# The first expert mixture of a four-stage model: one expert at a time, against four experts packed in three row blocks

## The chip, the cores and the metric

The kernel runs on one core of one Trainium2 chip. The metric is the device time of one execution in microseconds (us), the median of several runs. The core's engines work from queues of their own: TensorE (PE in the profile, its weight loads PEld), VectorE (DVE), ScalarE (ACT), GpSimd (POOL) and SyncE (SP, which here only issues DMAs).

## The reference, cut to what matters

The model has four stages with a layer norm behind each: a state-space mixer, an expert mixture with 32 experts, a gated delta rule, and a second expert mixture. All numbers are float32. The change is in the first expert mixture alone, on 1024 tokens of 256 numbers:

```python
router_probs = softmax(x @ gate_weight.T)
router_top_value, router_indices = top_k(router_probs, 8)
routing_weights = router_top_value / sum(router_top_value)
...                                  # secondary experts 5..8 may be rerouted to a primary one, by a similarity matrix
combine = sum(one_hot(rerouted_indices, 32) * routing_weights[..., None], axis=1)     # [1024, 32]
def expert_step(y, params):          # for each of the 32 experts
    wgu, wd, cw = params             # [192, 256], [256, 96], [1024]
    g, u = split(x @ wgu.T, 2)
    h = silu(g) * u                  # [1024, 96]
    return y + h @ wd.T * cw[:, None]
```

Every expert is computed for every token, and the combine weight (zero for most pairs) scales its output. The stage's result is x plus y.

## The kernel before, in words

`rerouted_experts` is one block of five hand-written engine programs that meet at semaphores; each engine runs its own list in order. `mem.XT` holds the tokens transposed ([128, 2, 1024]), `mem.X` and `mem.R` hold them by rows; `bank` are the eight PSUM banks of [128, 512].

First comes the router. TensorE makes the logits (L763), VectorE the softmax, the top eight and a one-hot table `oh` (L835 to L855), TensorE transposes half of that table (L768) and multiplies it by a block-diagonal similarity matrix `bd` (L773), ScalarE copies both out of PSUM (L810, L813), and VectorE reroutes and builds the combine weights `cw` (L866 to L888).

Then a hardware loop runs over the 32 experts, two weight buffers in turn. For each expert and each half of 512 tokens TensorE computes gate and up (L788, four products of 512 columns a half, weights 96 wide), ScalarE the silu (L819), VectorE the product `hh` (L896). Then TensorE does the down products (L800, eight of 256 columns, contracting over 96 rows), and VectorE adds each result, scaled by the token's combine weight, to `mem.R` (L902, eight a turn). `mem.R` starts as a copy of `mem.X` (L826). SyncE refills a weight buffer when its expert's down products have begun (L735, L736).

A profile shows each float32 product of this stage as two records, so an expert is 16 records of L788 and 16 of L800. The block ends with a barrier, and a second small block clears the stage's 24 semaphores; then the next layer norm starts (L138). The stage ahead, the mixer, ends in the same way with 61 semaphores (its last VectorE instruction is L649).

Of the kernel before, what the change touches and what calls it, by code (L numbers as in the profile page):

```python
# [7 lines left out]

# [7 lines left out]
F32 = mybir.dt.float32  # L16
# [667 lines left out]
B_THRESHOLD = 0.5  # L684


def rerouted_experts(nc, mem, dram):

    with ExitStack() as ctx:
        def sb(n, shape, dt=F32):  # L690
# [28 lines left out]
        wgu = sb("wgu", [P, 2, KT, 2 * B_FF])  # L719
        wd = sb("wd", [B_FF, 2, DM])  # L720
        sg = sb("sg", [B_FF, 2, 512])
        hh = sb("hh", [B_FF, 2, 512])
        got_w = [sem(f"got_w{u}") for u in range(2)]
        got_d = [sem(f"got_d{u}") for u in range(2)]
        gu_ready, sg_ready, h_ready, y_ready, y_added = (
            sem(n) for n in ("gu_ready", "sg_ready", "h_ready", "y_ready", "y_added"))


        with nc.Block() as block:

            @block.sync
            def _(sp):
                sp.dma_start(gw[:], dram["b_gw"].rearrange("(k p) e -> p k e", p=P)).then_inc(got_gw, 16)
                def weights(e, u):
                    sp.dma_start(wgu[:, u, :, :], dram["b_wgu"][e]).then_inc(got_w[u], 16)  # L735
                    sp.dma_start(wd[:, u, :], dram["b_wd"][e]).then_inc(got_d[u], 16)  # L736

                weights(0, 0)
                weights(1, 1)
# [19 lines left out]
            def _(pe):  # L759
                pe.wait_ge(got_gw, 16)  # L760
                for i in range(TILES):
                    for k in range(KT):
                        last = nc.tensor.matmul(bank[0][:, i * B_E:(i + 1) * B_E], mem.XT[:, k, i * P:(i + 1) * P], gw[:, k, :],  # L763
                                                start=k == 0, stop=k == KT - 1)
                last.then_inc(logit, 1)
                pe.wait_ge(oh_ready, 1)
                for i in range(TILES):
                    last = nc.tensor.transpose(bank[1 + i // 4][:, (i % 4) * P:(i % 4 + 1) * P],  # L768
                                               oh4[:, i, B_PRIM:, :].rearrange("p k e -> p (k e)"), mem.ident)
                    last.then_inc(oht_psum, 1)  # L770
                for i in range(TILES):
                    pe.wait_ge(oht_ready, i // 4 + 1)
                    last = nc.tensor.matmul(bank[3 + i // 4][:, (i % 4) * P:(i % 4 + 1) * P], oht[:, i, :], bd[:], start=True, stop=True)  # L773
                    last.then_inc(rs_psum, 1)


                pe.wait_ge(rs_ready, 2)
                pe.sem_inc(y_ready, 1)
                with pe.Fori(0, B_E // 2) as j:
                    for u in range(2):  # L780
                        e = 2 * j + u
                        pe.wait_ge(got_w[u], 16 * j + 16)
                        for half in range(2):

                            pe.wait_ge(h_ready, 2 * e + 1)
                            for part in range(2):
                                for k in range(KT):
                                    last = nc.tensor.matmul(bank[2 * half + part][0:B_FF, :],  # L788
                                                            wgu[:, u, k, part * B_FF:(part + 1) * B_FF],
                                                            mem.XT[:, k, half * 512:half * 512 + 512],  # L790
                                                            start=k == 0, stop=k == KT - 1)
                            last.then_inc(gu_ready, 1)
                        pe.wait_ge(got_d[u], 16 * j + 16)
                        for n in range(4):
                            if n % 2 == 0:
                                pe.wait_ge(h_ready, 2 * e + n // 2 + 2)
                            pe.wait_ge(y_added, 4 * e + 1)
                            for q in range(2):
                                i = 2 * n + q
                                last = nc.tensor.matmul(bank[4 + n][:, q * DM:(q + 1) * DM],  # L800
                                                        hh[:, i // 4, (i % 4) * P:(i % 4 + 1) * P], wd[:, u, :], start=True, stop=True)
                            last.then_inc(y_ready, 1)

            @block.scalar
            def _(act):
                act.wait_ge(centred, 1)
                nc.scalar.activation(prob[:], prob[:], ACT.Exp).then_inc(expd, 1)
                for n in range(2):
                    act.wait_ge(oht_psum, 4 * n + 4)
# [12 lines left out]
            def _(dve):  # L822
# [16 lines left out]
                for s in range(B_SEC):  # L839
                    dve.wait_ge(got_bd[s], 16)  # L840
# [1237 lines left out]
```

## Time and profile before

| | us |
|---|---|
| median of 3 runs | 2352.11 |
| the runs | 2347.64, 2352.11, 2364.21 |
| the profiled execution, its own time | 2357.4 |
| its span, first to last instruction | 2355.6 |
| of that, from the mixture's first DMA (L733) to its last add (L902) | 371.8 |

The span is what the trace shows; the execution's own time lies 1.8 us around it. "Granted clock" or PEclk is the TensorE clock as a share of 2.4 GHz: 1.00 is 2.4 GHz, 0.50 is 1.2 GHz.

### The profile page before, as it was taken

How to read it: one execution, taken by the hardware profiler on the slowest of the kernel's cores; microseconds unless marked ns; L12 is line 12 of the kernel's file. 1: busy time of each engine (PE TensorE's matmuls, PEld its weight loads, DVE VectorE, ACT ScalarE, POOL GpSimd, SP SyncE). 2: the span in 40 equal slices, each digit the busy share in tenths (PEclk: the TensorE clock that was granted, in tenths of full speed). 3: DMA queues.
4: the chain of work that ended last, by engine and by line, in shares of the span. 5: the costliest groups of instructions: out<-in, count | busy, mean ns of one | idle time of the engine just before them, and what ended most of it. 6: DMA issues, size and time to landing. Idle time of an engine off the chain costs nothing. (4 is left out here: it accounts for less than half of the span.)

```text
span 2355.6 us, 69704 instructions
## 1 busy us (share of the span) xinstructions
PE 1938.4 (82%) x27964; PEld 1282.5 (54%) x28024; DVE 1428.0 (61%) x2983; ACT 996.0 (42%) x2623; POOL 538.3 (23%) x506
## 2 busy tenths in 40 slices
PE   7998399999748999999999999999999983465520
PEld 4444255555425676666666666767676763444410
DVE  5565644444446877776767767767678744544423
ACT  4444122222234655655555646555556531123310
POOL 3111000000001223232323323232323230222254
PEclk9999699999778999999999999999999995699965
DMA  5000000000100000000000000000000000355533
GB/s 123 1 1 1 11 25 30 30 27 29 52 9 13 12 21 13 22 13 23 12 22 13 22 13 22 22 13 12 22 22 3 12 2 19 92 158 166 164 98 90
DMA packets 65047, 85.56 MB, mean 36 GB/s; under 512 B 18027, under 2 KB 53468, under 8 KB 64700
## 3 DMA queue, kind: packets, MB, share of 16 engines
q1 hardware_dynamic: 58044, 63.86, 9.3%
q0 software_dynamic: 6144, 16.79, 2.4%
q8 instruction: 215, 3.52, 0.6%
q14 instruction: 84, 0.69, 0.1%
q10 hardware_dynamic: 560, 0.71, 0.1%
HBM read 70.05 MB, written 11.27 MB: 35 GB/s over the span
## 5 line engine op out<-in xcount | busy, mean ns | idle before, releaser
L1280 DVE SCALAR_TENSOR_TENSOR c_cv<-bank,c_cw,c_cv 128x510 f32<-128x510 f32 (+2 forms) x384 | 285.0, 742 | 27.4 <-ACT c_cv L1233 22.9
L1205 PE MATMUL bank<-XT,c_wq 128*128 128x512 f32 x512 | 258.7, 641 | 39.1 <-DVE c_cv L1280 20.9
L788 PE MATMUL bank<-XT,b_wgu 128*96 128x512 f32 x512 | 225.1, 592 | 1.1 <-ACT b_rs L813 1.1
L1607 POOL TENSOR_TENSOR R<-R,c_rp 128x512 f32<-128x512 f32 x64 | 81.3, 1271 | 454.7 <-ACT c_rp L1576 454.7
L1205 PEld LDWEIGHTS bank<-XT,c_wq 128*128 128x128 f32 x512 | 95.6, 202 | 132.2 <-issue 103.9
L1233 ACT ACTIVATE c_cv<-bank,c_cw 128x512 f32<-128x512 f32 x128 | 87.5, 683 | 185.9 <-PE bank L1205 185.8
L896 DVE TENSOR_TENSOR b_hh<-b_sg,bank 96x512 f32<-96x512 f32 x64 | 43.6, 683 | 180.8 <-ACT b_sg L819 180.4
L788 PEld LDWEIGHTS bank<-XT,b_wgu 128*96 128x96 f32 x512 | 83.3, 163 | 123.1 <-issue 120.6
L819 ACT ACTIVATE b_sg<-bank 96x512 f32<-96x512 f32 x64 | 38.0, 593 | 227.7 <-PE bank L788 227.7
L800 PE MATMUL bank<-b_wd,b_hh 96*128 96x256 f32 x512 | 117.8, 383 | 14.4 <-DVE b_hh L896 14.4
L1549 PE MATMUL bank<-c_wo,c_gt 128*128 128x256 f32 x512 | 126.2, 391 | 1.3 <-DVE c_gt L1590 1.3
L1597 POOL TENSOR_TENSOR c_ors<-c_om,c_pows 128x8 f32<-128x8 f32 x32 | 52.5, 1639 | 307.8 <-DVE c_om L1582 307.8
L800 PEld LDWEIGHTS bank<-b_wd,b_hh 96*128 96x128 f32 x512 | 97.8, 192 | 43.9 <-issue 30.9
L1535 PE MATMUL bank<-XT,c_wz 128*128 128x512 f32 x256 | 120.7, 615 | 0.0
L1331 PEld LDWEIGHTS bank<-c_inv,c_up 32*32 32x32 f32 x8192 | 83.3, 106 | 60.7 <-issue 57.0
L1895 POOL DMA_INDIRECT d_xe<-x,d_who x64 | 64.6, 1009 | 202.4 <-PE bank L1914 105.1
L1348 PEld LDWEIGHTS bank<-c_tb,c_nb 32*32 32x32 f32 x8192 | 85.3, 106 | 46.8 <-issue 46.7
L1348 PE MATMUL bank<-c_tb,c_nb 32*32 32x32 f32 x8192 | 101.7, 195 | 8.3 <-issue 4.2
L1907 PE MATMUL bank<-d_tid,d_slot 128*128 128x2 bf16 x512 | 22.7, 165 | 101.4 <-DVE d_slot L1969 101.4
L1549 PEld LDWEIGHTS bank<-c_wo,c_gt 128*128 128x128 f32 x512 | 96.9, 194 | 15.4 <-DVE c_gt L1590 1.5
L661 DVE TENSOR_TENSOR a_wt<-bank,a_gt 128x512 f32<-128x512 f32 x128 | 84.6, 687 | 33.7 <-ACT bank L501 33.2
L902 DVE SCALAR_TENSOR_TENSOR R<-bank,b_cw,R 128x256 f32<-128x256 f32 x256 | 103.2, 472 | 2.7 <-PE bank L800 2.6
(333 smaller groups left out, 4231.3 us busy)
## 6 DMA issues: line engine op xcount, KB each, us to landing
d_wgu<-in_d_wgu SPq DMA_DIRECT2D x64, 192.0 KB, 2.4
c_wq<-in_c_wq SPq DMA_DIRECT2D x16, 512.0 KB, 4.3
ye<-d_ye SPq DMA_DIRECT2D x64, 128.0 KB, 1.7
b_wgu<-in_b_wgu SPq DMA_DIRECT2D x32, 192.0 KB, 2.4
d_wd<-in_d_wd SPq DMA_DIRECT2D x64, 96.0 KB, 2.1
c_wz<-in_c_wz SPq DMA_DIRECT2D x16, 256.0 KB, 2.7
c_wo<-in_c_wo SPq DMA_DIRECT2D x16, 256.0 KB, 2.8
b_wd<-in_b_wd SPq DMA_DIRECT2D x32, 96.0 KB, 2.1
```

The costliest lines, as they stand in the source:

```text
L661: nc.vector.tensor_tensor(wt[:, at % A_RING, :, :], four(bank[at % A_RING][:]), gt[:, i, :].unsqueeze(1).to_broadcast([P, 4, P]), ALU.mult ...
L788: last = nc.tensor.matmul(bank[2 * half + part][0:B_FF, :], wgu[:, u, k, part * B_FF:(part + 1) * B_FF], mem.XT[:, k, half * 512:half * 51 ...
L800: last = nc.tensor.matmul(bank[4 + n][:, q * DM:(q + 1) * DM], hh[:, i // 4, (i % 4) * P:(i % 4 + 1) * P], wd[:, u, :], start=True, stop=True)
L902: last = nc.vector.scalar_tensor_tensor(out=mem.R[:, i, :], in0=bank[4 + n][:, q * DM:(q + 1) * DM], scalar=cw[:, i, bass.ds(e, 1)], in1=m ...
L1205: last = nc.tensor.matmul(b[:], wq[:, s, k, ct * P:(ct + 1) * P], mem.XT[:, k, p * 512:p * 512 + 512], start=k == 0, stop=k == KT - 1)
L1233: nc.scalar.activation(cv[:, ct, :], b[:], ACT.Copy, scale=cw[:, s, ct, C_TAPS - 1:C_TAPS]).then_inc(tap0, 1)
L1280: nc.vector.scalar_tensor_tensor(out=acc[:, :, back:], in0=src[:, :, 0:SEQ - back], scalar=cw[:, s, ct, w:w + 1], in1=acc[:, :, back:], op ...
L1331: last = nc.tensor.matmul(A[x, bcol(q)], up[x, p, q, x], inv[x, p, q, :], start=True, stop=True)
L1348: last = nc.tensor.matmul(B[x, bcol(q)], nb[x, p, q, :], tb[x, p, q, :], start=True, stop=True)
L1535: last = nc.tensor.matmul(b[:], wz[:, s, k, tile(r)], mem.XT[:, k, p * 512:p * 512 + 512], start=k == 0, stop=k == KT - 1)
L1549: last = nc.tensor.matmul(b[:, q * 256:(q + 1) * 256], gt_[:, r, tile(a)], wo[:, s, r, :], start=r == 0, stop=r == C_R - 1)
L1607: nc.gpsimd.tensor_tensor(r, r, rp[:, n, :], ALU.add).then_inc(added, 1)
```

## The change

Four experts have 4 x 96 = 384 rows, which are three blocks of 128. The host lays the weights out so: `b_wgu` by group of four experts, `b_wd` likewise. There are 8 groups and two halves of 512 tokens, so 16 units (half, group) of 3 blocks, 48 blocks in all. The weights of all 8 groups have buffers of their own, and SyncE issues their loads one behind the other at the start. A block is four gate and up products; the result `hh` has 128 full rows. The down products now give the model dimension by rows and tokens by columns, and are summed in PSUM over all 24 blocks of a half (banks 4 and 5, then 6 and 7). At the end of a half the sum is copied out, transposed back and added to `mem.X` (L894, L826, L921 of the changed kernel).

The combine weights can no longer be applied behind the down product. They are transposed, stored to DRAM (`cw_t`), and loaded back so that each row of a block holds its expert's weights of the 512 tokens (`cwb`, six loads a unit, each a broadcast of one 2 KB row to 32, 64 or 96 partitions, three units ahead). GpSimd multiplies them into `hh` before the down products, which run five units behind gate and up. The router's instructions are laid between the first blocks on each engine. The number of the stage's semaphores goes from 24 to 47.

```diff
@@ SyncE
-                with sp.Fori(0, B_E // 2 - 1) as j:
-                    for u in range(2):
-                        sp.wait_ge(y_ready, 8 * j + 4 * u + 5)
-                        weights(2 * j + u + 2, u)
+                for g in range(B_GROUPS):
+                    if g:
+                        sp.dma_start(wgu[:, g], dram["b_wgu"][g]).then_inc(got_w[g], 16)
+                    sp.dma_start(wd[:, g], dram["b_wd"][g]).then_inc(got_d[g], 16)
+                sp.wait_ge(cwt_ready, 2)
+                sp.dma_start(dram["cw_t"], cwt[:]).then_inc(cwt_out, 16)
+                sp.wait_ge(cwt_out, 16)
+                for u, (h, g) in enumerate(UNITS):
+                    until(sp, h_ready, B_BLK * (u - B_CW + 1))
+                    for b in range(B_BLK):
+                        for e, r0, r1 in packed_pieces(b):
+                            row = dram["cw_t"][B_GROUP * g + e:B_GROUP * g + e + 1, tokens(h)]
+                            sp.dma_start(cwb[r0:r1, u % B_CW, b, :], row.to_broadcast([r1 - r0, 512])).then_inc(got_cwb[u % B_CW], 16)
@@ GpSimd
+                for u in range(N_UNIT):
+                    pieces = sum(len(packed_pieces(b)) for b in range(B_BLK))
+                    pool.wait_ge(got_cwb[u % B_CW], 16 * pieces * (u // B_CW + 1))
+                    for b in range(B_BLK):
+                        pool.wait_ge(t_ready, B_BLK * u + b + 1)
+                        t = hh[:, u % B_SLOTS, b, :]
+                        nc.gpsimd.tensor_tensor(t, t, cwb[:, u % B_CW, b, :], ALU.mult).then_inc(h_ready, 1)
@@ TensorE
+                def gate_up(u, b):
+                    (h, g), n = UNITS[u], B_BLK * u + b
+                    if b == 0 and h == 0:
+                        pe.wait_ge(got_w[g], 16)
+                    until(pe, t_ready, n - 1)
+                    for part, ready in enumerate((g_ready, u_ready)):
+                        for k in range(KT):
+                            last = nc.tensor.matmul(bank[2 * (n % 2) + part][:], wgu[:, g, k, part, b, :], mem.XT[:, k, tokens(h)],
+                                                    start=k == 0, stop=k == KT - 1)
+                        last.then_inc(ready, 1)
+                def down(u):
...
+                    for b in range(B_BLK):
+                        pe.wait_ge(h_ready, B_BLK * u + b + 1)
+                        for m in range(KT):
+                            last = nc.tensor.matmul(bank[4 + 2 * h + m][:], wd[:, g, b, m * P:(m + 1) * P], hh[:, u % B_SLOTS, b, :],
+                                                    start=g == 0 and b == 0, stop=g == B_GROUPS - 1 and b == B_BLK - 1)
+                    last.then_inc(d_done, 1)
...
+                after = {2: router_transposes, 4: router_similar, 13: router_turned}
+                for u in range(N_UNIT + B_BEHIND):
+                    if u < N_UNIT:
+                        for b in range(B_BLK):
+                            gate_up(u, b)
+                            if B_BLK * u + b in after:
+                                after[B_BLK * u + b]()
+                    if u == B_GROUPS + B_BEHIND:
+                        back(0)
+                    if u >= B_BEHIND:
+                        down(u - B_BEHIND)
+                back(1)
@@ VectorE
-                        nc.vector.tensor_tensor(hh[:, half, :], sg[:, half, :], bank[2 * half + 1][0:B_FF, :], ALU.mult).then_inc(h_ready, 1)
...
-                                last = nc.vector.scalar_tensor_tensor(out=mem.R[:, i, :], in0=bank[4 + n][:, q * DM:(q + 1) * DM],
-                                                                  scalar=cw[:, i, bass.ds(e, 1)], in1=mem.R[:, i, :],
-                                                                  op0=ALU.mult, op1=ALU.add)
+                def gated(count=1):
+                    for n in itertools.islice(mults, count):
+                        u, b = n // B_BLK, n % B_BLK
+                        dve.wait_ge(sg_ready, n + 1)
+                        dve.wait_ge(u_ready, n + 1)
+                        until(dve, d_done, u - B_SLOTS + 1)
+                        nc.vector.tensor_tensor(hh[:, u % B_SLOTS, b, :], sg[:, n % 2, :], bank[2 * (n % 2) + 1][:], ALU.mult).then_inc(t_ready, 1)
```

TensorE's order in the router, before (`b_oh` is the one-hot table, `b_oht` its transposed copy, L788 gate and up, L800 down):

```order
L763 MATMUL bank0<-b_gw,XT 128x32 [waits b_got_gw]
L763 MATMUL bank0<-b_gw,XT 128x32 x15
L768 MATMUL bank1<-masks,b_oh 128x128 [waits b_oh_ready]
L768 MATMUL bank1<-masks,b_oh 128x128 x3
L768 MATMUL bank2<-masks,b_oh 128x128 x4
L773 MATMUL bank3<-b_bd,b_oht 128x128 [waits b_oht_ready] x4
L773 MATMUL bank4<-b_bd,b_oht 128x128 [waits b_oht_ready] x4
L779 UNCONDITIONAL_BRANCH [waits b_rs_ready]
```

And the same place after, from the second block on (L806 is gate and up, L833 the transposes, L840 the similarity product):

```order
L806 MATMUL bank3<-XT,b_wgu 128x512 x2
L806 MATMUL bank0<-XT,b_wgu 128x512 [waits b_t_ready]
L806 MATMUL bank0<-XT,b_wgu 128x512
L806 MATMUL bank1<-XT,b_wgu 128x512 x2
L833 MATMUL bank6<-masks,b_oh 128x128 [waits b_oh_ready]
L833 MATMUL bank6<-masks,b_oh 128x128 x3
L833 MATMUL bank7<-masks,b_oh 128x128 x4
L806 MATMUL bank2<-XT,b_wgu 128x512 [waits b_t_ready,b_got_w1]
L806 MATMUL bank2<-XT,b_wgu 128x512
L806 MATMUL bank3<-XT,b_wgu 128x512 x2
```

The router's transposes stand behind the third block of gate and up, where before no expert product was issued until both of the router's TensorE steps were done.

TensorE's order where the down products begin, after (L846 turns the combine weights, L817 is down; between these two pieces stand the blocks 15 to 17 of L806, in the same pattern):

```order
L806 MATMUL bank3<-XT,b_wgu 128x512 x2
L846 MATMUL bank6<-masks,b_cw 32x128 [waits b_cw_made]
L846 MATMUL bank6<-masks,b_cw 32x128 x3
L846 MATMUL bank7<-masks,b_cw 32x128 x4
L806 MATMUL bank0<-XT,b_wgu 128x512 [waits b_t_ready]
...
L817 MATMUL bank4<-b_hh,b_wd 128x512 [waits b_h_ready,b_got_d0]
L817 MATMUL bank5<-b_hh,b_wd 128x512
L817 MATMUL bank4<-b_hh,b_wd 128x512 [waits b_h_ready]
```

The combine weights must be there 14 blocks in, and GpSimd's first product 18 blocks in; before, the first down product stood behind the first expert's gate and up.

## Rows read from the trace of the kernel before

**Rows 1.** The page, part 1: busy time of each engine over the span.
```profile
PE 1938.4 (82%) x27964; PEld 1282.5 (54%) x28024; DVE 1428.0 (61%) x2983; ACT 996.0 (42%) x2623; POOL 538.3 (23%) x506
```

**Rows 2.** Windows of the mixture: length, busy time PE, PEld, DVE, ACT, POOL, clock, DMA share, GB/s.
```profile
256.00:259.50 3.50, 3.44 (x17) 3.30 (x16) 0.03 (x1) 0.00 (x0) 0.00 (x0) 0.50 0.00 0
...
400.00:450.00 50.00, 50.00 (x158) 27.54 (x157) 21.85 (x50) 12.35 (x15) 0.00 (x0) 1.00 0.10 30
```

**Rows 3.** Waits from 303 to 622 us: who waited for whom, total us, times, longest.
```profile
ACT b_sg L819 <- PE bank L788: 221.9, 62, 7.3
DVE b_hh L896 <- ACT b_sg L819: 180.4, 62, 3.2
```

**Rows 4.** Timeline of one expert: start us, us, engine, line, operation, shapes, count.
```profile
404.33 7.03 PE L788 MATMUL bank<-XT,b_wgu 128*96 128x512 f32 x16
...
411.19 3.62 PE L800 MATMUL bank<-b_wd,b_hh 96*128 96x256 f32 x16
...
414.65 7.03 PE L788 MATMUL bank<-XT,b_wgu 128*96 128x512 f32 x16
```

**Rows 5.** Timeline of the router; in brackets the engine's idle time before, and its releaser.
```profile
252.40 7.04 PE L763 MATMUL bank<-b_gw,XT 128*128 128x32 f32 x32 [3.60 <-DMA b_gw<-in_b_gw]
...
267.94 1.97 PE L768 MATMUL bank<-masks,b_oh 128*128 128x128 f32 x8 [8.51 <-DVE b_oh L855]
...
269.73 3.23 PE L773 MATMUL bank<-b_bd,b_oht 128*128 128x128 f32 x16
...
274.08 7.10 PE L788 MATMUL bank<-XT,b_wgu 128*96 128x512 f32 x16 [1.12 <-ACT b_rs L813]
...
290.46 4.00 DVE L888 TENSOR_REDUCE b_cw<-b_oh 128x32 f32<-128x256 f32 x8
...
295.61 4.56 PE L800 MATMUL bank<-b_wd,b_hh 96*128 96x256 f32 x11 [14.43 <-DVE b_hh L896]
```

**Rows 6.** Timeline at the ends of the mixer and of the mixture, VectorE.
```profile
235.24 0.48 DVE L649 SCALAR_TENSOR_TENSOR R<-bank,a_rstd,X 128x256 f32<-128x256 f32 x1 [0.66 <-POOL a_rstd L542]
240.54 2.71 DVE L138 BATCH_NORM_STATS2 ln_a_stats<-R 128x6 f32<-128x256 f32 x8 [4.82 <-PEq L92]
...
619.09 3.22 DVE L902 SCALAR_TENSOR_TENSOR R<-bank,b_cw,R 128x256 f32<-128x256 f32 x8
...
624.44 2.71 DVE L138 BATCH_NORM_STATS2 ln_b_stats<-R 128x6 f32<-128x256 f32 x8 [2.13 <-PEq L92]
```

**Rows 7.** A full-width weight load in the mixer (timeline), and two windows where expert products restart.
```profile
17.66 0.19 PEld L334 LDWEIGHTS bank<-XT,a_win 128*128 128x128 f32 x1 [0.24 <-issue]
...
298.60:299.60 1.00, 1.00 (x4) 0.76 (x4) 0.15 (x2) 0.00 (x0) 0.00 (x0) 0.53 0.00 0
299.60:300.60 1.00, 1.00 (x6) 0.90 (x5) 0.88 (x3) 0.00 (x0) 0.00 (x0) 1.00 0.00 0
```

**Rows 8.** GpSimd's products and adds of 128x512: ns min/median/max; the second row from the page.
```profile
L1405 POOL TENSOR_TENSOR c_pm<-c_ex,c_gr x64: 1262/1444/1452, 695.7 to 1892.9; 128x512 f32<-128x512 f32 x64
...
L1607 POOL TENSOR_TENSOR R<-R,c_rp 128x512 f32<-128x512 f32 x64 | 81.3, 1271 | 454.7 <-ACT c_rp L1576 454.7
```

**Rows 9.** DMA issues (KB each, us to landing), one issue's own time, and a window at the kernel's start.
```profile
c_wq<-in_c_wq SPq DMA_DIRECT2D x16, 512.0 KB, 4.3
ye<-d_ye SPq DMA_DIRECT2D x64, 128.0 KB, 1.7
...
c_rows<-in_c_dt_bias SPq DMA_DIRECT2D x1, 16.0 KB, 3.5
...
635.67 0.42 SPq L1033 DMA_DIRECT2D c_rows<-in_c_A_log  x1
...
7.00:10.00 3.00, 3.00 (x15) 3.00 (x15) 0.00 (x0) 0.26 (x1) 3.00 (x2) 1.00 0.91 310
```

**Rows 10.** A VectorE product of 128x512 with one PSUM operand, and a ScalarE copy of 128x512.
```profile
L661 DVE TENSOR_TENSOR a_wt<-bank,a_gt 128x512 f32<-128x512 f32 x128 | 84.6, 687 | 33.7 <-ACT bank L501 33.2
...
633.06 0.59 ACT L159 COPY XT<-bank 128x512 f32<-128x512 f32 x1 [0.27 <-PE bank L170]
```

More of the change, by code:

```diff
@@ L9 @@
+import itertools
 from contextlib import ExitStack
@@ L684, with packed_pieces @@
 B_THRESHOLD = 0.5
+B_GROUP = 4
+B_GROUPS = B_E // B_GROUP
+B_BLK = B_GROUP * B_FF // P
+B_BEHIND = 5
+B_SLOTS = B_BEHIND + 2
+B_CW = 3
+def packed_pieces(block):
+    out, row = [], block * P
+    while row < (block + 1) * P:
+        e = row // B_FF
+        end = min((e + 1) * B_FF, (block + 1) * P)
+        out.append((e, row - block * P, end - block * P))
+        row = end
+    return out
 def rerouted_experts(nc, mem, dram):
@@ new lines, in back @@
+                def back(h):
+                    pe.wait_ge(yc_ready, 2 * h + 2)
+                    for q in range(2):
+                        for s in range(2):
+                            for m in range(KT):
+                                last = nc.tensor.transpose(bank[4 + 2 * h + q][:, s * DM + m * P:s * DM + (m + 1) * P],
+                                                           yc[:, m, (2 * q + s) * P:(2 * q + s + 1) * P], mem.ident)
+                        last.then_inc(yt_psum, 1)
@@ new lines, in router_transposes, with router_similar @@
+                def router_transposes():
+                    pe.wait_ge(oh_ready, 1)
+                    for i in range(TILES):
+                        last = nc.tensor.transpose(bank[6 + i // 4][:, (i % 4) * P:(i % 4 + 1) * P],
+                                                   oh4[:, i, B_PRIM:, :].rearrange("p k e -> p (k e)"), mem.ident)
+                        last.then_inc(oht_psum, 1)
+                def router_similar():
+                    for i in range(TILES):
+                        pe.wait_ge(oht_ready, i // 4 + 1)
+                        last = nc.tensor.matmul(bank[4 + i // 4][:, (i % 4) * P:(i % 4 + 1) * P], oht[:, i, :], bd[:], start=True, stop=True)
+                        last.then_inc(rs_psum, 1)
@@ L760, in _, with router_turned @@
+                def router_turned():
+                    pe.wait_ge(cw_made, 1)
+                    for i in range(TILES):
+                        last = nc.tensor.transpose(bank[6 + i // 4][0:B_E, (i % 4) * P:(i % 4 + 1) * P], cw[:, i, :], mem.ident)
+                        last.then_inc(cwt_psum, 1)
                 pe.wait_ge(got_gw, 16)
@@ L771, in _ @@
[L771 to L802, printed above, removed]
@@ L804, in _, with silu, take_transposes @@
+                back(1)
             @block.scalar
             def _(act):
+                def silu(n):
+                    act.wait_ge(g_ready, n + 1)
+                    until(act, t_ready, n - 1)
+                    nc.scalar.activation(sg[:, n % 2, :], bank[2 * (n % 2)][:], ACT.Silu).then_inc(sg_ready, 1)
+                def take_transposes():
+                    for n in range(2):
+                        act.wait_ge(oht_psum, 4 * n + 4)
+                        nc.scalar.copy(oht[:, 4 * n:4 * n + 4, :], bank[6 + n][:].rearrange("p (q t) -> p q t", q=4)).then_inc(oht_ready, 1)
@@ L821, in _ @@
+                for n in range(B_BLK * N_UNIT):
+                    silu(n)
+                    if n in after:
+                        after[n]()
+                take_down(1)
             @block.vector
             def _(dve):
-                dve.sem_inc(h_ready, 1)
-                dve.sem_inc(y_added, 1)
-                step.inc(nc.vector.tensor_copy(mem.R[:], mem.X[:]))
+                mults = iter(range(B_BLK * N_UNIT))
+                def gated(count=1):
[5 more added lines that the diff above has]
+                        nc.vector.tensor_tensor(hh[:, u % B_SLOTS, b, :], sg[:, n % 2, :], bank[2 * (n % 2) + 1][:], ALU.mult).then_inc(t_ready, 1)
@@ L827, in _, with add_residual @@
+                def add_residual(h):
+                    for q in range(2):
+                        dve.wait_ge(yt_psum, 2 * h + q + 1)
+                        i = 4 * h + 2 * q
+                        nc.vector.tensor_tensor(mem.R[:, i:i + 2, :].rearrange("p i d -> p (i d)"), bank[4 + 2 * h + q][:],
+                                                mem.X[:, i:i + 2, :].rearrange("p i d -> p (i d)"), ALU.add).then_inc(r_ready, 1)
                 wide = lambda ap, n: ap.unsqueeze(2).to_broadcast([P, ap.shape[1], n])
```

114 lines of the change are left out of this document (63 added, 51 removed).

## The prediction, made before the changed kernel ran

> **What bounds the kernel now.** The page's busy shares come first: TensorE is busy 82% of the span, no other engine more than 61% [rows 1]. That is a mean over four stages, so the second view is the windows of the mixture alone. From 400 to 450 us TensorE is busy 50.00 of 50.00 us at granted clock 1.00 (2.4 GHz), VectorE 21.85, ScalarE 12.35, GpSimd nothing [rows 2]. Being busy does not yet mean that it sets the pace, so the third view is the waits: ScalarE waits 221.9 us for TensorE's gate and up products, VectorE 180.4 us for ScalarE, and PE itself is listed only as the one that others wait for [rows 3]. The fourth is the timeline of one expert: L788 starts at 404.33, L800 at 411.19, the next L788 at 414.65 [rows 4]. A period is 10.32 us; 16 records of 512 columns take 6.86, which is 0.429 each, and 16 of 256 columns take 3.46, or 0.216. Time goes by columns streamed, and there is no gap. So in the expert loop only fewer streamed columns, or a faster clock, can save time.
>
> The fifth view is the timeline of the router, which is the other part of the stage. The logits end at 259.44 (252.40 + 7.04); the first expert product starts at 274.08; its 16 records are done at about 281.2, and the first down product comes only at 295.61, after 14.43 us in which TensorE waits for VectorE's `hh`, which stands behind the combine weights (done at 290.46 + 4.00 = 294.46) [rows 5]. So 14.6 us before the first product and 14.4 behind it, 29 us, are router time that TensorE spends mostly idle. The last add ends at 619.09 + 3.22 = 622.31 [rows 6].
>
> I count from the end of the logits, because up to there both kernels do the same on TensorE: before, 622.31 - 259.44 = 362.9 us.
>
> **The change part by part.**
>
> *Products.* A block has 4 products of 512 columns, 48 blocks make 192; the down products are 2 a block, 96 in all. Together 288 products, or 576 records of 512 columns. The weights are now 128 wide and not 96. The mixer has records of this width: a weight load takes 0.19 us with 0.24 us of idle time before it, start to start 0.43, the same spacing as here [rows 4, 7]. So 576 x 0.429 = 247.0 us, where the loop before takes 32 x 10.32 = 330.2. This is the largest term, -83 us, and the surest: the packing fills rows that were streamed past before.
>
> *Router steps that stay on TensorE.* Three sets in the stream: 8 transposes, the similarity products, 8 transposes of the combine weights; and 8 transposes when the first half goes back. Before, the first set took 1.97 and the second 3.23 us at the low clock [rows 5]; in a stream at 2.4 GHz I take half: 1.0 + 1.6 + 1.0 + 1.0 = 4.6. The upper end is the low-clock price, 9.2, the lower end is half of 4.6.
>
> *The clock.* The logits leave TensorE at 0.50 [rows 2], and the first block now follows them at once. At the other restart of this stage the clock stays near 0.50 from 295.61 until 299.6 [rows 5, 7]: 4 us, of which half is lost. I take 2.0, with 0 and 3 as ends.
>
> *The tail.* Behind the last down product come two ScalarE copies (0.59 each [rows 10]), 8 transposes (1.0) and two VectorE adds of 128x512 (0.69 each [rows 10]); with 0.2 us at the handovers 4.1 us.
>
> *Semaphores.* From VectorE's last instruction to the next layer norm it is 4.82 us behind the mixer with 61 semaphores, and 2.13 behind the mixture with 24 [rows 6]. (4.82 - 2.13) / 37 = 0.073 each; 23 more cost 1.7 us. Below, 0.
>
> The sum from 259.44: 247.0 + 4.6 + 2.0 + 4.1 = 257.7, then 1.7 more; 362.9 - 257.7 - 1.7 = 103.5 us saved. This holds if TensorE waits for nobody else, and that has to be gone through.
>
> *The first block's weights.* 786 KB now come behind the small gate weight. 512 KB landed in 4.3 us [rows 9], so these take between 4.3 and 6.6 after their issue near 251: 255 to 258, before 259.4. The similarity matrix is queued behind them; its three VectorE steps come to about 259 and delay nothing by more than 1 us.
>
> *VectorE in the router.* It works in order, so a product of `hh` stands behind router steps, and TensorE may be two blocks ahead of it. A block takes TensorE 8 x 0.429 = 3.43 us. VectorE's router takes 35.0 us from the logits to the combine weights, its waits included (294.46 - 259.44), and 12 products are laid between, 12 x 0.69 = 8.3 [rows 10]: 43.3, so 302.7 if it waits for nothing. But its twelfth product needs 12 blocks: 259.44 + 12 x 3.43 + 2.0 + 2.6 = 305.2, then 0.7, then the 4.0 of L888: 309.9. TensorE wants the weights after 14 blocks, 259.44 + 48.0 + 4.6 = 312.1. So TensorE paces the router, with 2.2 us to spare.
>
> *The way of the combine weights.* Transposed at 313.1, copied out by ScalarE (two copies, behind one silu) at 314.5, stored: 128 KB landed in 1.7 us [rows 9], so about 316.7 with the semaphore. Then the six loads of the first unit, 0.42 us an issue [rows 9], 2.6 in all, and landing within 3.5 (the slowest broadcast here [rows 9]): 322.8. GpSimd's product of 128x512 takes 1.27 to 1.45 [rows 8]: 324.2. TensorE wants it after 18 blocks, at 259.44 + 61.7 + 5.6 = 326.8. Spare: 2.6 us.
>
> By the Trainium skill ("SBUF — State Buffer", the section on Door 1, the DMA port swizzle) a transfer onto 64 partitions reaches no more ports than one onto 32, and two transfers onto different halves run one after the other; its figure is 196 GB/s for 64 partitions. An estimate by that page: a unit's 786 KB then take 4.0 us and not the 2.6 in which the loads are issued, which would use up 1.4 of the 2.6 us spare. By the rule, then, the sum stays and the first rival below comes nearer; no row here shows a load onto 64 partitions alone.
>
> *Steady state.* A unit takes TensorE 3 x 3.43 + 5.15 = 15.4 us. VectorE has 3 x 0.69, ScalarE as much, GpSimd 3 x 1.45 = 4.4 at the most, SyncE 6 x 0.42. Nothing comes near 15.4. The 256 scaled adds that VectorE had are gone. If GpSimd's product took three times as long, TensorE would still hide it.
>
> **From the sum to a time.** The profiled execution took 2357.4 us: 2357.4 - 103.5 = 2253.9. It lies 5.3 above the median of the runs, and the median would go to 2248.6. I forecast 2250.
>
> **Rivals.**
>
> *1. The factors come late, and TensorE waits once at its first down product.* For it: all 9.4 MB of weights are now queued at once ahead of the store of `cw_t`. At 512 KB in 4.3 us, 122 GB/s [rows 9], they would take 77 us, until 328; the store would land at 330 instead of 316.7, and the wait is 13.3 - 2.6 = 10.7: 2261. Against it: with several loads in flight the kernel's start moves 310 GB/s [rows 9], by which the weights are in by 282. 12%.
>
> *2. The router is not hidden: the change does not do what it says.* VectorE's in-order list makes blocks wait for router steps and router steps for blocks, and the 29 us stay. 2250 + 29 = 2279. For it: the spare above is 2.2 us, small, and the chain has 35 us of steps that each wait for the one before. Against it: between two blocks VectorE has at most 4.0 us of router work at one place (L888), and TensorE may run two blocks ahead. 5%.
>
> *3. Slower: the broadcast loads set the pace.* There are 96, and each reads one 2 KB row 32 to 96 times. If they go one at a time at the 3.5 us of the slowest broadcast in the trace [rows 9], a unit takes 21 us and not 15.4: the last lands at 316.7 + 16 x 21 = 652.7, and with GpSimd 1.3, down 5.1, the tail 4.1 and the semaphores 1.7 the stage ends at 664.9, 42.6 later than before: 2395. It decides from (622.3 - 12.2 - 316.7) / 96 = 3.06 us a load. Against it: those 3.5 us are mostly the way of a single 16 KB load that others ran beside, and here up to three units are in flight. 5%, of which 2% near no change.
>
> **How the numbers follow.** The forecast's case has 78%; its own range is 2238 to 2264: below, no loss to the clock (-2), cheaper transposes (-2.3), no price for semaphores (-1.7), and 4.5 that the fastest run lies under the median; above, the low-clock price of the transposes (+4.6), 1 more for the clock, and the 5.3 of the profiled execution over the median, with a few us for what the earlier start shifts in the stages behind. The range for 8 in 10 takes in rival 1 and goes up to nearly all of rival 2: 2236 to 2276. Faster by over 1% (23.5 us, about what a measurement of this kernel can tell from no change) means under 2328.6; the forecast and rivals 1 and 2 all are: 95%. Within 1%: 2%. Slower: 3%.
>
> **What would show it.** In the changed profile: 16 records of L806 in 6.86 us; TensorE busy without a gap from about 252 to 513, at clock 1.00 from about 263 on; the factors done near 310 and the first L817 near 327; VectorE's last add near 517, GpSimd busy 61 to 70 us. A wait of TensorE for `b_h_ready` at the first down product shows rival 1; for `b_t_ready` or `b_cw_made` rival 2; at each unit's down products rival 3. Product records spaced wider than 0.429 us would break the main term.

## The result: 2241.65 us, inside the forecast range, and the profile after

| | before | after |
|---|---|---|
| median, us | 2350.62 (2347.64 to 2364.21) | 2241.65 (2236.6 to 2265.95) |
| ratio, 95% interval | | 0.9546 [0.9468, 0.9624] |
| profiled execution, own time | 2357.4 | 2242.45 |

Four runs of each kernel stand here, three of them of before those shown ahead. Forecast were 2250 us and a range of 2236 to 2276. A run over 1.5% above the fastest of its kernel is left out of the medians and ratios given from here on. The saving is 109 us by the medians, 115 by the two profiles. The stage's own part of it is smaller and steadier, and that is what the forecast's sum was about. It is read between two instructions that no change touches, VectorE's first one in the layer norm ahead of the mixture and the first in the layer norm behind it: 624.44 - 240.54 = 383.9 us before [rows 6], 521.33 - 241.11 = 280.2 after. Where the other 11 us come from is the matter of the experiment that runs the same two kernels again.

The page of the changed kernel, part 1 (beside [rows 1]): over the whole span TensorE has 74 us less work, VectorE 114 less, GpSimd 62 more.

```profile
PE 1864.6 (83%) x27600; PEld 1209.7 (54%) x27600; DVE 1313.6 (59%) x2714; ACT 950.1 (42%) x2582; POOL 600.1 (27%) x554
```

Windows of the changed kernel (columns as in [rows 2]):

```profile
264.00:266.00 2.00, 2.00 (x4) 0.73 (x4) 1.28 (x15) 0.59 (x1) 0.00 (x0) 0.60 1.04 421
...
400.00:450.00 50.00, 50.00 (x118) 22.20 (x117) 6.89 (x10) 7.05 (x12) 12.93 (x11) 1.00 0.14 48
```

From 400 to 450 us TensorE is as full as before and at the same clock. VectorE fell from 21.85 to 6.89 us, ScalarE from 12.35 to 7.05, and neither paid anything, because neither set the pace. The first blocks run at half clock (0.50 from 262 to 264 us) until between 264 and 266 us.

Timeline of TensorE, changed kernel (beside [rows 4, 5]):

```profile
253.34 7.04 PE L852 MATMUL bank<-b_gw,XT 128*128 128x32 f32 x32 [3.65 <-DMA b_gw<-in_b_gw]
260.19 13.22 PE L806 MATMUL bank<-XT,b_wgu 128*128 128x512 f32 x24
273.25 1.04 PE L833 MATMUL bank<-masks,b_oh 128*128 128x128 f32 x8
274.13 7.03 PE L806 MATMUL bank<-XT,b_wgu 128*128 128x512 f32 x16
281.00 1.95 PE L840 MATMUL bank<-b_bd,b_oht 128*128 128x128 f32 x16
282.78 31.07 PE L806 MATMUL bank<-XT,b_wgu 128*128 128x512 f32 x72
313.68 1.04 PE L846 MATMUL bank<-masks,b_cw 128*32 128x128 f32 x8
314.56 13.90 PE L806 MATMUL bank<-XT,b_wgu 128*128 128x512 f32 x32
```

No row from the second on has a bracket, so TensorE had no idle time between them. Start to start, 16 records take 6.87 us (274.13 to 281.00), 0.429 each. The router's three sets take 0.88, 1.78 and 0.88 us of the stream.

The way of the combine weights, all engines, changed kernel (beside [rows 5]):

```profile
307.72 4.13 DVE L994 TENSOR_REDUCE b_cw<-b_oh 128x32 f32<-128x256 f32 x8
...
313.26 0.10 PEld L846 LDWEIGHTS bank<-masks,b_cw 128*32 128x32 f32 x1 [0.24 <-issue]
...
314.32 1.05 ACT L888 COPY b_cwt<-bank 32x512 f32<-32x512 f32 x2 [1.56 <-PE bank L846]
315.40 0.33 SPq L775 DMA_DIRECT2D cw_t<-b_cwt  x1
317.96 17.21 SPq L782 DMA_DIRECT2D b_cwb<-cw_t  x31
323.79 12.29 POOL L795 TENSOR_TENSOR b_hh<-b_hh,b_cwb 128x512 f32<-128x512 f32 x10 [72.07 <-DMA b_cwb<-cw_t]
...
328.29 5.31 PE L817 MATMUL bank<-b_hh,b_wd 128*128 128x512 f32 x12
```

The combine weights are done at 311.85, 1.4 us ahead of 313.26, where TensorE loads them for their transposes; GpSimd's first product (1.27 us of the ten) ends at 325.06, 2.8 us ahead of the weight load at 327.87 for the first L817. Forecast were spares of 2.2 and 2.6.

The end of the stage, changed kernel (beside [rows 6]):

```profile
509.42 5.31 PE L817 MATMUL bank<-b_hh,b_wd 128*128 128x512 f32 x12
...
514.77 1.07 ACT L894 COPY b_yc<-bank 128x512 f32<-128x512 f32 x2 [32.02 <-PE bank L817]
...
515.89 1.09 PE L826 MATMUL bank<-masks,b_yc 128*128 128x128 f32 x8 [1.16 <-ACT b_yc L894]
516.59 1.29 DVE L921 TENSOR_TENSOR R<-bank,X 128x512 f32<-128x512 f32 x2 [31.98 <-PE bank L826]
...
521.33 2.71 DVE L139 BATCH_NORM_STATS2 ln_b_stats<-R 128x6 f32<-128x256 f32 x8 [3.45 <-PEq L93]
```

The last add ends at 517.88, 257.5 us after the logits; the sum said 257.7.

Waits of the changed kernel from 255 to 518 us (beside [rows 3]):

```profile
ACT b_sg L873 <- PE bank L806: 174.9, 48, 8.9
DVE b_hh L915 <- PE bank L806: 152.3, 43, 7.9
...
PE bank L826 <- ACT b_yc L894: 1.2, 1, 1.2
```

The largest waits are for TensorE. Its products wait once, the 1.2 us at the end; PE has no row for a wait on GpSimd's factors or on a router step. One row names GpSimd as the releaser of a weight load of L817, for 0.2 us; that is the 0.24 us that stands before almost every weight load here, so it is no delay.

### The profile page after: what moved, and what is told of

Read it like the earlier page. It is cut to its first block and busy times, and to the rows that moved or that the text cites. A ratio compares the mean times of both kernels' runs of the same rounds, so it can differ in the third digit from the quotient of the medians.

```text
span 2240.7 us, 67686 instructions
## 1 busy us (share of the span) xinstructions
PE 1864.6 (83%) x27600; PEld 1209.7 (54%) x27600; DVE 1313.6 (59%) x2714; ACT 950.1 (42%) x2582; POOL 600.1 (27%) x554
## 5 line engine op out<-in xcount | busy, mean ns | idle before, releaser
L806 PE MATMUL bank<-XT,b_wgu 128*128 128x512 f32 x384 | 169.8, 600 | 0.0
L915 DVE TENSOR_TENSOR b_hh<-b_sg,bank 128x512 f32<-128x512 f32 x48 | 33.0, 688 | 159.9 <-PE bank L806 152.3
L806 PEld LDWEIGHTS bank<-XT,b_wgu 128*128 128x128 f32 x384 | 73.7, 193 | 91.6 <-issue 91.6
L795 POOL TENSOR_TENSOR b_hh<-b_hh,b_cwb 128x512 f32<-128x512 f32 x48 | 59.9, 1266 | 174.3 <-DVE b_hh L915 102.3
L1642 PEld LDWEIGHTS bank<-c_wo,c_gt 128*128 128x128 f32 x512 | 96.8, 194 | 15.4 <-DVE c_gt L1683 1.5
L873 ACT ACTIVATE b_sg<-bank 128x512 f32<-128x512 f32 x48 | 28.7, 597 | 174.9 <-PE bank L806 174.9
L502 ACT ACTIVATE bank<-bank 128x512 f32<-128x512 f32 x128 | 72.6, 582 | 62.3 <-PE bank L372 62.3
L1424 PE MATMUL bank<-c_inv,c_up 32*32 32x32 f32 x8192 | 97.1, 194 | 1.3 <-DVE c_inv L1540 0.7
```

Of the source, the lines that this page charges most:

```text
L502: nc.scalar.activation(bank[at % A_RING][:], bank[at % A_RING][:], ACT.Exp).then_inc(e_ready, 1)
L806: last = nc.tensor.matmul(bank[2 * (n % 2) + part][:], wgu[:, g, k, part, b, :], mem.XT[:, k, tokens(h)], start=k == 0, stop=k == KT - 1)
L1424: last = nc.tensor.matmul(A[x, bcol(q)], up[x, p, q, x], inv[x, p, q, :], start=True, stop=True)
L1642: last = nc.tensor.matmul(b[:, q * 256:(q + 1) * 256], gt_[:, r, tile(a)], wo[:, s, r, :], start=r == 0, stop=r == C_R - 1)
```

## The experiments

In the table and below, "stage" is the time from the first layer norm instruction ahead of the mixture to the first one behind it. The changed kernel was profiled four times: 280.2, 278.7, 279.7, 278.7, mean 279.3. The kernel before three times: 383.9, 385.0, 385.0, mean 384.6.

### The router ahead of the products

```diff
-                after = {2: router_transposes, 4: router_similar, 13: router_turned}
+                after = {}
+                router_transposes()
+                router_similar()
+                router_turned()
```

The same on ScalarE, and VectorE's `gated()` calls inside the router go behind it.

> The changed kernel with the whole router ahead of the first expert product on every engine. Counted from the end of the logits to the mixture's last add (257.5 us in the changed kernel). Theory (laying the router beside the products is worth its own length): the combine weights come 35 us after the logits, their transposes take 2 us more at the low clock, then 576 records at 0.429 us = 247, 2 us for the clock and 3.4 for the tail: about 290, so 32 us more than the changed kernel, about 2274 us in all. Rival (the packing alone made the gain, and the interleaved router only waits elsewhere): within 5 us of 257.5. A gain of the changed kernel's router between 5 and 25 us would say that part of it was not hidden.

Measured: stage 311.6 (572.70 - 261.13), 32.2 more than the changed kernel's mean; 2285.24 us, 0.9669 [0.9588, 0.975] of before. TensorE's timeline of this kernel:

```profile
272.97 7.03 PE L852 MATMUL bank<-b_gw,XT 128*128 128x32 f32 x32 [3.64 <-DMA b_gw<-in_b_gw]
287.50 1.97 PE L833 MATMUL bank<-masks,b_oh 128*128 128x128 f32 x8 [7.50 <-DVE b_oh L958]
289.29 3.67 PE L840 MATMUL bank<-b_bd,b_oht 128*128 128x128 f32 x16
...
314.07 1.89 PE L846 MATMUL bank<-masks,b_cw 128*32 128x128 f32 x8 [21.11 <-DVE b_cw L991]
```

The two waits, 7.5 and 21.1 us, are the router's own VectorE time, now bare: 28.6. The other 3.6 are the three router sets on TensorE, which take 7.1 us here, at a granted clock near 0.50 (0.52 from 287 to 293 us), and 3.5 in the changed kernel. The theory holds: hiding the router is worth 32 us.

### Blocks of 96 rows, all else as changed

```diff
-B_BLK = B_GROUP * B_FF // P
-B_BEHIND = 5
-B_SLOTS = B_BEHIND + 2
+B_BLK = B_GROUP
+B_BEHIND = 4
+B_SLOTS = B_BEHIND + 1
-        wgu = sb("wgu", [P, B_GROUPS, KT, 2, B_BLK, P])
+        wgu = sb("wgu", [P, B_GROUPS, KT, 2, B_BLK, B_FF])
```

`wd`, `sg`, `hh` and `cwb` get 96 rows likewise, and a block's weights are one expert's. The down products run four units behind in place of five.

> The changed kernel with four blocks of 96 rows a group in place of three of 128, all else of the change kept (weights loaded at once, sum in PSUM, combine weights on GpSimd, router beside the products; down products four units behind in place of five, for room). Theory (time goes by columns streamed): 64 blocks of 12 records are 768 records x 0.429 = 329.5 us against 247.1, so 82 us more than the changed kernel, the last add 340 us after the logits, about 2324 us in all, with each record still 0.429 us apart. Rival (the gain came from freeing VectorE and the per-expert handovers, not from the rows): under 20 us more than the changed kernel.

Measured: stage 361.0 (616.74 - 255.74), 81.7 more than the changed kernel; 2336.64 us, 0.9907 [0.9864, 0.9949] of before. Two rows of TensorE's timeline here:

```profile
451.11 7.03 PE L811 MATMUL bank<-b_hh,b_wd 96*128 96x512 f32 x16
457.98 13.90 PE L800 MATMUL bank<-XT,b_wgu 128*96 128x512 f32 x32
```

A unit is 48 records, again 0.429 apart (451.11 to 457.98 is 16 of them), where the packed unit has 36. Time goes by records streamed, the same at 96 and at 128 rows. Packing is worth 82 us, and without it the rest of the change still saves 384.6 - 361.0 = 23.6.

The two parts add to 113.9 us where the change saved 105.3 (384.6 - 279.3). The missing 8.6 are no mystery in size: before, one expert's 6.9 us of products already lay beside the router, and the added semaphores cost 1.3. This attribution is argued from rows, not tried.

### GpSimd's product three times

```diff
+                        for _ in range(2):
+                            spared.inc(nc.gpsimd.tensor_tensor(spare[:], t, cwb[:, u % B_CW, b, :], ALU.mult))
+                            spared.wait(pool)
                         nc.gpsimd.tensor_tensor(t, t, cwb[:, u % B_CW, b, :], ALU.mult).then_inc(h_ready, 1)
```

> GpSimd makes each product with the combine weights three times (twice into a spare tile, with a wait between). Theory, as the prediction said of the steady state: 9 x 1.27 = 11.4 us a unit, and about 12 with the waits, against TensorE's 15.4, so only the first unit's down products wait, some 1 to 5 us in all; from the second unit on TensorE has no gap, and VectorE's product stays at 0.69 us. Rival (GpSimd and VectorE hinder each other at the memory, so the product is not free): VectorE's product or GpSimd's gets slower by over a third, a unit goes over 15.4 us and the stage is longer by 16 times the excess, 20 us or more.

Measured: stage 283.4 (536.68 - 253.27), 4.1 more than the changed kernel's mean. TensorE's timeline and windows of this kernel, at the first down products:

```profile
339.19 1.96 PE L821 MATMUL bank<-b_hh,b_wd 128*128 128x512 f32 x4
343.01 3.37 PE L821 MATMUL bank<-b_hh,b_wd 128*128 128x512 f32 x4 [1.87 <-POOL b_hh L799]
346.92 1.98 PE L821 MATMUL bank<-b_hh,b_wd 128*128 128x512 f32 x4 [0.54 <-POOL b_hh L799]
348.74 10.46 PE L810 MATMUL bank<-XT,b_wgu 128*128 128x512 f32 x24
```

```profile
343.00:345.00 2.00, 1.99 (x3) 0.97 (x4) 0.00 (x0) 0.00 (x0) 1.92 (x2) 0.62 0.00 0
345.00:347.00 2.00, 1.46 (x3) 0.08 (x1) 0.00 (x0) 0.00 (x0) 1.92 (x3) 0.53 0.00 0
```

The first unit waits 1.87 and 0.54 us; from 348.74 on there is no gap, and VectorE's product keeps its 0.687 us (33.0 us for 48). The claim that a threefold product is hidden holds for the steady state and fails by two short waits at the start. Behind them the granted clock was 0.62 and 0.53, and four records took 3.37 us instead of 1.96. Together that is 3.8 of the 4.1 us.

### One broadcast load at a time

```diff
                             sp.dma_start(cwb[r0:r1, u % B_CW, b, :], row.to_broadcast([r1 - r0, 512])).then_inc(got_cwb[u % B_CW], 16)
+                            landed += 16
+                            sp.wait_ge(got_cwb[u % B_CW], landed)
```

> SyncE waits for each of the 96 broadcast loads before it issues the next. Theory (only the loads in flight together keep them off the path; a unit pays for 6 x 2.57 us at most): at 0.44 us an issue and the shortest landing of 2.4 us a load takes about 2.9, a unit 17.5 instead of 15.4, the last lands near 318 + 16 x 17.5 = 598, and the last add comes near 608, 90 us later than in the changed kernel; at the 3.5 us of the prediction's slower rival 662. Rival (landing is short by itself and only long in company): under 2.5 us a load, a unit stays under 15.4, and only the first unit is late: 5 to 12 us in all.

Measured: stage 331.7 (589.40 - 257.71), 52.4 more than the changed kernel. The loads, with median times to landing, and SyncE's last stretch of issues here:

```profile
b_cwb<-cw_t SPq DMA_DIRECT2D x32, 192.0 KB, 2.6
b_cwb<-cw_t SPq DMA_DIRECT2D x32, 128.0 KB, 2.8
```

```profile
506.96 64.90 SPq L783 DMA_DIRECT2D b_cwb<-cw_t  x27
```

```profile
351.39 8.25 PE L820 MATMUL bank<-b_hh,b_wd 128*128 128x512 f32 x12 [6.34 <-POOL b_hh L798]
...
515.58 5.42 PE L820 MATMUL bank<-b_hh,b_wd 128*128 128x512 f32 x12 [0.55 <-POOL b_hh L798]
530.67 7.38 PE L820 MATMUL bank<-b_hh,b_wd 128*128 128x512 f32 x12 [9.67 <-POOL b_hh L798]
...
575.77 7.02 PE L820 MATMUL bank<-b_hh,b_wd 128*128 128x512 f32 x12 [7.32 <-POOL b_hh L798]
```

27 issues span 64.9 us, 2.5 us a load with all that lies between (26 intervals): the theory's 2.9 was too dear and the rival's price nearly right. But the rival's conclusion was wrong. A unit's loads take 15.0 us, hardly less than TensorE's 15.4, so they never get ahead; GpSimd waits for them at each of the 16 units (waits of this kernel from 320 to 590 us):

```profile
POOL b_hh L798 <- DMA b_cwb<-cw_t: 250.5, 16, 81.7
```

In the middle TensorE has work of its own beside that and waits for nobody. The last five units have only down products left, 5.15 us each, and there the loads set the pace: from 515.58 to 575.77 four units take 60.2 us in place of 20.6, which is 39.6. The first unit adds 9.3 (6.34 of waiting, and 8.25 us for 12 records that take 5.31 at full clock), the last one's low clock 1.7 (7.02 - 5.31), the 0.55 comes on top: 51.1, and by the first profile of the changed kernel the stage grew by 51.5. Loads that just keep up with a unit of average length set the pace at the drained end, which needs a unit in a third of that time.

### Products that only keep TensorE busy

```diff
+                    if name == "ln_a":
+                        for _ in range(3):
+                            nc.tensor.matmul(mem.bank[7][:], mem.ident, mem.XT[:, 0, 0:512], start=True, stop=True)
...
+                for _ in range(2):
+                    nc.tensor.matmul(bank[7][:], mem.ident, mem.XT[:, 0, 0:512], start=True, stop=True)
                 pe.wait_ge(got_gw, 16)
```

> Five products without use on TensorE (a 128x512 product with the unit matrix, into a bank that nobody reads): three at the start of the layer norm ahead of the mixture, two while the gate weights are awaited. Theory (the logits' 7.04 us and the first block's loss of 2.8 us are the price of a low clock that follows TensorE's idle time): the logits end 2 to 3.5 us sooner after their start, the first blocks lose under 1 us, and from the layer norm's first instruction to the mixture's last add the changed kernel's 276.8 us become 271 to 274. Rival (the clock at this place does not follow from TensorE's own idle time): the logits stay at 7.0, and the two products that stand ahead of them make the stage 0 to 1 us longer.

Measured: to the last add 271.6 us (523.61 + 1.29 - 253.35), stage 275.0 against 279.3; 2235.62 us against 2247.84 for the changed kernel timed beside it. Their ratios to before, 0.9478 [0.9436, 0.9521] and 0.9551 [0.9495, 0.9607], overlap, so the whole time alone does not show it. TensorE's timeline:

```profile
253.35 5.15 PE L168 MATMUL bank<-XT,masks 128*128 128x512 f32 x6 [6.16 <-PEq L93]
...
262.74 1.95 PE L853 MATMUL bank<-XT,masks 128*128 128x512 f32 x4 [1.79 <-PEq L93]
264.60 3.76 PE L857 MATMUL bank<-b_gw,XT 128*128 128x32 f32 x32
268.20 12.24 PE L809 MATMUL bank<-XT,b_wgu 128*128 128x512 f32 x24
```

The logits take 3.76 us instead of 7.04, so their time was the clock's. The first 24 records still take 12.24 and not 10.46, where the theory said that they lose under 1 us, and a window of this kernel shows why:

```profile
269.00:271.00 2.00, 2.00 (x4) 0.86 (x3) 1.42 (x5) 0.58 (x2) 0.00 (x0) 0.50 0.96 366
```

The clock fell once more behind the logits.

### 37 semaphores more

```diff
+        idle = [sem(f"idle{k}") for k in range(37)]
```

> 37 semaphores that nobody uses are added to the mixture's stage, 84 in place of 47. Theory (each semaphore is one clear at the stage's end, 0.073 us): the gap ahead of the next layer norm's first instruction goes from 3.45 to 6.2 us. By the change's own difference, 1.32 us for 23 or 0.057 each, 5.6. Rival (the gap is the two barriers and the rest is chance): it stays within 0.3 of 3.45.

```profile
522.18 2.71 DVE L139 BATCH_NORM_STATS2 ln_b_stats<-R 128x6 f32<-128x256 f32 x8 [5.56 <-PEq L93]
```

That row, VectorE's timeline of this kernel, shows a gap of 5.56 us against 3.45. (5.56 - 3.45) / 37 is 0.057 us each, the change's own 1.32 / 23, and not the forecast's 0.073 from the mixer's end.

### The same two kernels again: where the other 11 us are

> The changed kernel once more, unaltered. Theory (12.9 us of the profile-to-profile difference lie in the gated delta stage, whose code is the same, and are the granted clock of that run, not the change): from the layer norm behind the mixture to the next one the time is anywhere from 1322 to 1336 us, going with the granted clock in the stage's first 130 us, while from the layer norm ahead of the mixture to the one behind it the 280.2 us return within 0.5. Rival (the earlier end of the mixture shortens the next stage): that stage takes 1323 within 2 us again.

> The kernel before, unaltered, on the same chip as the two runs of the changed kernel of this series. From the layer norm behind the mixture to the next one it took 1335.8 us in the first profile, the changed kernel 1322.9 and 1323.1. Theory (that difference is the chip or the run, not the change): here the kernel before and the changed kernel lie within 5 us of each other in this stage. Rival (the change shortens the stage behind it): the kernel before takes 10 us or more longer there than the changed kernel, in both pairs. From the layer norm ahead of the mixture to the one behind it: 383.9 within 1.

> The changed kernel on the same chip. Theory and rival as for the kernel before: the gated delta stage within 5 us of the kernel before's by the theory, 10 us or more shorter by the rival. From the layer norm ahead of the mixture to the one behind it 278.7 to 280.2 us, the two values had so far.

> The kernel before once more on the same chip, so that the spread between two runs of one kernel stands beside the difference between the two kernels. Theory: the two runs of the kernel before differ in the gated delta stage by about as much as they differ from the changed kernel. Rival: they agree within 3 us and lie 10 us above the changed kernel.

> The changed kernel a second time on the same chip, as the pair to the other run of the kernel before: by the theory the four stage times mix, by the rival the two of the changed kernel lie 10 us below the two of the kernel before.

Nothing is edited here. First VectorE instruction of the three layer norms in each profile, us:

| kernel | ahead of the mixture | behind it | behind the delta stage | mixture | delta stage |
|---|---|---|---|---|---|
| before, first profile | 240.54 | 624.44 | 1960.18 | 383.9 | 1335.7 |
| after, first profile | 241.11 | 521.33 | 1844.21 | 280.2 | 1322.9 |
| changed again | 241.49 | 520.23 | 1843.35 | 278.7 | 1323.1 |
| before, one chip | 241.12 | 626.14 | 1956.04 | 385.0 | 1329.9 |
| changed, that chip | 278.47 | 558.20 | 1888.80 | 279.7 | 1330.6 |
| before, that chip | 240.65 | 625.69 | 1953.55 | 385.0 | 1327.9 |
| changed, that chip | 241.30 | 519.96 | 1848.57 | 278.7 | 1328.6 |

The first repeat, alone, spoke for the rival (1323.1), and the bound of 0.5 us for the mixture was too tight (1.5). The four profiles on one chip settle it: the delta stage takes 1329.9 and 1327.9 us in the kernel before, 1330.6 and 1328.6 in the changed one. The 12.9 us of the first two profiles are not the change. Over all profiles of the changed kernel and its variants this stage, whose code is the same in all of them, takes from 1320.4 us (in the experiment below) to 1336.4 (with the router ahead). The first theory's other half, that it goes with the granted clock of its first 130 us, does not hold: that is 0.72 both in the run with 1322.9 us and in the one with 1336.4. What lengthens the stage stays open. The mixer, too, which nobody touched, ended 37 us later in one run, an execution of 2285.07 us, and 12 to 22 later in six runs of variants; TensorE's clock there was 0.50 from 100 to 150 us in the run with 37, and 1.00 in the run with 241.30. The row is of the first of the two:

```profile
100.00:150.00 50.00, 47.75 (x253) 19.63 (x250) 16.19 (x27) 13.93 (x26) 3.77 (x4) 0.50 0.00 1
```

Why the clock differs between runs of one kernel stays open.

### Warm products and a shorter end

```diff
-        got_w, got_d = ([sem(f"{n}{g}") for g in range(B_GROUPS)] for n in ("got_w", "got_d"))
+        got_w = [sem(f"got_w{g}") for g in range(B_GROUPS)]
+        got_d = [sem("got_d0")] + got_w[1:]
...
+                dve.wait_ge(d_done, N_UNIT)
+                dve.wait_ge(yt_psum, 2)
+                nc.vector.tensor_copy(yc[:, 1, :], bank[7][:]).then_inc(yc_ready, 1)
                 add_residual(1)
```

> The warm products of the earlier run, with two small cuts at the end of the stage: a group's two weight loads count on one semaphore from the second group on (7 semaphores fewer, at the measured 0.057 us each 0.4), and VectorE makes one of the last two copies out of PSUM beside ScalarE's (0.5). Theory: from the layer norm ahead of the mixture to the one behind it 275.0 us become 274.1, the gap ahead of the layer norm goes from 3.45 to 3.05, and the time of both kernels is beaten: about 2236 against the changed kernel's 2242 to 2254, which the whole time can hardly show. Rival (the 275.0 of one profile was chance, since the changed kernel alone went from 278.7 to 280.2): 277 or more.

```profile
274.43 4.39 PE L858 MATMUL bank<-b_gw,XT 128*128 128x32 f32 x32
278.63 13.30 PE L810 MATMUL bank<-XT,b_wgu 128*128 128x512 f32 x24
...
534.03 1.09 PE L830 MATMUL bank<-masks,b_yc 128*128 128x128 f32 x8 [0.78 <-DVE b_yc L1007]
...
539.06 2.71 DVE L139 BATCH_NORM_STATS2 ln_b_stats<-R 128x6 f32<-128x256 f32 x8 [3.05 <-PEq L93]
```

The gap is 3.05, as worked out, and TensorE waits 0.78 instead of 1.16 us for the copies, 0.38 of the 0.5. But the stage took 275.8 and not 274.1: this time the first 24 records took 13.30 us instead of 12.24 and the logits 4.39 instead of 3.76, 1.7 together. The median is 2244.62 us, 0.9504 [0.9457, 0.9552] of before. Against the mean of the changed kernel the warm products shortened the stage by 4.3 us, and here by 2.7 beside the 0.8 of the two cuts; in the whole time a gain over the changed kernel is not shown.

## Why the prediction was right, point by point

*Products, 247.0.* Right to the record: 0.429 us start to start at 128 rows. The 96-row kernel shows that this term is the packing, 82 us.

*Router steps on TensorE, 4.6.* 0.88 + 1.78 + 0.88 and 0.88 for the transposes back: 4.4. Half of the low-clock price came near.

*The clock, 2.0.* Mis-sized within its ends: the first 24 records took 13.22 us instead of 10.46, so 2.8; in the repeat 11.94, so 1.5. The size changes from run to run.

*The tail, 4.1.* From the last record's place in the stream (509.42 + 12 x 0.429 = 514.57) to 517.88 it is 3.3. The sum put all 8 transposes ahead of the adds; the first add starts at 516.59, 0.4 us before the last transpose ends. The rest is in copies, adds and handovers that were each a little shorter than assumed.

*Semaphores, 1.7.* 1.32, at 0.057 each. The price was taken from another stage's end, and the experiment with 37 more shows that it was too high.

*The sum.* 257.5 us were measured where 257.7 stood. That it came within 0.2 is partly luck: the clock was put 0.8 too low, the tail 0.8 and the router steps 0.2 too high. The main term, the products, owes nothing to that.

*The router hidden, rival 2.* It did not come. Every step came ahead of TensorE's weight load for it: the one-hot table by 3.0 us, its transposed copies by 5.6, the combine weights by 1.4, less than the 2.2 forecast. Taking the cover away cost 32 us, near the 29 of that rival's price.

*The factors late, rival 1.* It needed weights at 122 GB/s. The whole 9.4 MB were in by about 277, where the forecast's own side of the argument said 282:

```profile
256.00:275.00 19.00, 19.00 (x56) 11.07 (x56) 10.15 (x41) 4.56 (x7) 0.00 (x0) 0.75 1.02 414
275.00:280.00 5.00, 5.00 (x13) 2.27 (x12) 0.73 (x2) 1.12 (x2) 0.00 (x0) 1.00 0.38 150
```

*The loads set the pace, rival 3.* Its formula was sound and its price too high. Even one at a time a load takes 2.5 us, under the 3.06 from which it would decide, and that kernel's stage is still 53 us shorter than before (384.6 - 331.7). The 3.5 us were also not the slowest broadcast in the trace of the kernel before: `c_rows<-in_c_A_log` landed in 3.7 us and `a_rows<-in_a_rows`, 64 KB, in 7.2. Nothing in the outcome hung on that.

*From the sum to a time.* 103.5 us were forecast for the stage; the first pair of profiles gives 103.7 and the means of all profiles 105.3. The kernel before took 1.1 us more in its later profiles than in the one the sum was made against, and the changed one 0.9 less on the mean than in its first. The allowance for "what the earlier start shifts in the stages behind" measured nothing: within 1 us on one chip. The 8 us by which the median lies under 2250 come from no term of the sum; the delta stage alone differs by more than that between runs.

*The rule on the ports.* The prediction weighed the Trainium skill, "SBUF — State Buffer", the section on Door 1, against an own estimate for the first unit's loads. Alone, a load onto 96 rows landed in 2.6 us and one onto 64, with a third less to carry, in 2.8. That order agrees with the rule that 64 rows reach only half of the ports. In the changed kernel, with many loads in flight, the order is not there (3.0 us for 96 rows, 2.9 for 64), and no cost shows: first issue to first product is 5.8 us (317.96 to 323.79), as the own estimate had it (316.7 to 322.8).

## What to carry to other kernels

Where a stage streams float32 products back to back, count records times their spacing; rows that a product left empty cost as much here as full ones, and filling them was worth their share. A chain of small dependent steps is best laid between such products, and whether it fits is decided by its spare at each point where the full engine asks for it, which can be read off the rows beforehand. Look at the drained end of a pipeline by itself: a feeder that keeps up in the middle can set the pace there.

## What the runs showed of the hardware that was not expected

- Sixteen queued loads of 384 and 768 KB moved 414 GB/s over 19 us, where the kernel's start had shown 310 [rows 9]. The Trainium skill, "DMA: Bandwidth & Descriptors", the section on where 436 GB/s comes from, gives 435 as the ceiling of the memory ports and says that about 358 per core binds for loads from the chip's main memory; the same section quotes 425 for one load of 16 MB. This core went past the 358 and stayed below the other two.
- In the kernel with the threefold product a wait of 1.87 us was followed by a granted clock of 0.62 and 0.53 over 4 us. Behind the wait of 6.34 us in the kernel with one load at a time it was 0.50 from 351.4 to 355.4 us and 1.00 from 357.4 on.
- With warm products the clock fell behind the 3.76 us of logits although TensorE's timeline has no gap there: 1.00 from 263 to 267 us, 0.50 from 269 to 271, 1.00 again from 273. What brought it down stays open.
